# Centred tokens transposed beside spread roots, x loaded in two halves, and the first casts reordered

## What was changed

The first norm works by halves of two chunks, and x comes in two loads. In both norms VectorE now only subtracts the mean (`centre`); TensorE transposes the centred tokens and, by a second pair of transposes, spreads the roots over all partitions (`spread_root`); ScalarE copies the centred half to SBUF, and VectorE multiplies it there with the spread roots in PSUM (`normalise`). The second half of the first norm's transposes sits between the up matmuls. `project_value_bias`, with its wait for `late_loaded`, stands ahead of the second norm's transposes on TensorE, and the copy of its row ahead of the second norm's copies on ScalarE. The query casts are done by halves of 64 queries around the first key cast, the second key stack follows the first scores, and the first three units' scores come in another order. The warm-up matmuls are 2 and 3, where they were 7, 3 and 4. (Left out below: semaphore names and the counts that follow from the new order.)

```diff
@@ -59,7 +59,7 @@
 W_BUFS = 3
-WARM_NORM, WARM_SPLIT, WARM_END = (7, 3), 4, 2
+WARM_NORM, WARM_END = (2, 3), 2
 def seat(h):
...
@@ -182,7 +182,7 @@
-        xn4 = [w[0][:, 0, NC * i:NC * i + NC, :] for i in range(2)]
+        xc4 = [w[0][:, 0, NC * i:NC * i + NC, :] for i in range(2)]
         xnT = [w[0][:, 1, 0:NC, :].rearrange("p m t -> p (m t)"), xn2T[:]]
         hT = w[0][:, 3].rearrange("p (i m) t -> p i (m t)", m=NC)
...
@@ -215,6 +215,13 @@
             return ps_x[:, 1024:1536] if G < NC - 1 else ps_s[:, 3 * COLS:4 * COLS]
+        def norm_banks(i, hf):
+            if i == 0:
+                return ps_x[:, 512 * hf:512 * hf + HALF_S], ps_x[:, 512 * (2 + hf):512 * (2 + hf) + HALF_S]
+            return ps_s[:, HALF_S * hf:HALF_S * (hf + 1)], ps_s[:, S * (1 + 2 * hf):S * (1 + 2 * hf) + HALF_S]
         def post(G, i, n=P):
             if G == NC - 1:
...
@@ -294,18 +303,25 @@
         LATER = [slice(P, 2 * P), slice(2 * P, S)]
         N_STORED = 16 * 3 * PARTS
-        def cast_queries(copy, share, of_heads):
-            rows = slice(HALF * share, HALF * share + HALF)
-            src = ps_x[rows].rearrange("r (h q) -> r h q", h=H)
+        def cast_queries(copy, share, of_heads, units):
+            rows, q = slice(HALF * share, HALF * share + HALF), slice(HALF * units, HALF * units + HALF)
+            src = ps_x[rows].rearrange("r (h q) -> r h q", h=H)[:, :, q]
             if of_heads:
-                return copy(qh[rows, 0].rearrange("r (a hp) q -> r hp a q", hp=2)[:, share],
+                return copy(qh[rows, 0, :, q].rearrange("r (a hp) q -> r hp a q", hp=2)[:, share],
                             src.rearrange("r (a hp) q -> r hp a q", hp=2)[:, share])
-            return copy(qq[rows, 0].rearrange("r h (q two) -> r two h q", two=2)[:, share],
+            return copy(qq[rows, 0, :, q].rearrange("r h (q two) -> r two h q", two=2)[:, share],
                         src.rearrange("r h (q two) -> r two h q", two=2)[:, share])
-        K_SHARE = [4, 6]
+        FIRST_SCORED = [(0, 0), (1, 0), (0, 1), (2, 0), (1, 1), (2, 1)]
+        def place(t, pair):
+            return FIRST_SCORED.index((t, pair)) + 1 if t < 3 else 2 * t + pair + 1
+        K_SHARE = [4, 4]
         def cast_keys(copy, share, hf):
...
@@ -332,7 +348,8 @@
         @block.sync
         def _(sp):
-            sp.dma_start(x_in, x_t).then_inc(x_loaded, 16)
+            for hf in range(2):
+                sp.dma_start(x_in[:, 2 * hf:2 * hf + 2], x_t[:, 2 * hf:2 * hf + 2]).then_inc(x_loaded[hf], 16)
             for loads, loaded in ((cst_loads, cst_loaded), (up_loads, up_loaded), (relk_loads, relk_loaded), (down_loads, down_loaded),
                                   ([(stk_f, stk)], stk_loaded), (qkv_loads, qkv_loaded), (tv_loads, tv_loaded), (late_loads, late_loaded)):
                 for dst, src in loads:
...
@@ -366,10 +383,17 @@
             def transpose_half(i, hf):
                 for m in (2 * hf, 2 * hf + 1):
-                    pe.wait_ge(xn_made, NC * i + m + 1)
-                    bank = ps_s[:, HALF_S * hf:HALF_S * hf + HALF_S] if i else ps_x[:, 512 * hf:512 * hf + HALF_S]
-                    mm = pe.transpose(bank[:, P * (m % 2):P * (m % 2) + P], xn4[i][:, m, :], ident)
+                    pe.wait_ge(xc_made, NC * i + m + 1)
+                    mm = pe.transpose(norm_banks(i, hf)[0][:, P * (m % 2):P * (m % 2) + P], xc4[i][:, m, :], ident)
                 mm.then_inc(transposed, 1)
+            def spread_root(i, hf):
+                pe.wait_ge(rstds, 2 * i + hf + 1)
+                for m in (2 * hf, 2 * hf + 1):
+                    mm = pe.transpose(norm_banks(i, hf)[1][:, P * (m % 2):P * (m % 2) + P],
+                                      rstd4[:, m:m + 1].to_broadcast([P, P]), ident)
+                mm.then_inc(rstd_known, 1)
             def warm(n, bank):
...
@@ -408,7 +432,7 @@
                 pe.wait_ge(late_loaded, 16 * N_LATE)
-                pe.matmul(ps_s[:, S:S + P], bv_sb[:].to_broadcast([P, P]), wo_sb[:],
+                pe.matmul(ps_x[:, S:S + P], bv_sb[:].to_broadcast([P, P]), wo_sb[:],
                           start=True, stop=True).then_inc(bias_row_done, 1)
             def project_values():
...
@@ -423,8 +447,8 @@
                 if j == 0 and g > 0 and 0 in chunks:
                     pe.wait_ge(q_ready[g], 64)
                 for c in chunks:
-                    if c % 2 == 0:
-                        at_least(pe, evacuated, 2 * t + c // 2 - 1)
+                    if c % 2 == 0 and t > 0:
+                        pe.wait_ge(evacuated, place(t - 1, c // 2))
                     bank = ps_s[:, COLS * c:COLS * c + COLS]
                     for a in range(H // 2):
                         pe.matmul(bank[:, 2 * UQ * a:2 * UQ * (a + 1)], k2[:, a, P * c:P * c + P],
...
@@ -561,19 +585,16 @@
             pe.wait_ge(zeros_set, 1)
-            pe.wait_ge(cst_loaded, 16)
-            for hf in range(2):
-                transpose_half(0, hf)
-            pe.wait_ge(up_loaded, 16 * len(up_loads))
-            for hf in range(2):
+            def first_up(hf, half):
                 pe.wait_ge(xnT_made, hf + 1)
-                for i in range(NC):
+                for i in (2 * half, 2 * half + 1):
                     mm = pe.matmul(ps_s[:, HALF_S * (NC * hf + i):HALF_S * (NC * hf + i + 1)], w1_sb[:, P * i:P * i + P],
                                    xnT[0][:, HALF_S * hf:HALF_S * (hf + 1)], start=True, stop=True)
-                    if i % 2 == 1:
-                        mm.then_inc(up_done, 1)
-            pe.wait_ge(down_loaded, 16 * len(down_loads))
-            for hf in range(2):
+                mm.then_inc(up_done, 1)
+            def first_down(hf):
                 pe.wait_ge(relu_done, hf + 1)
                 for m in (2 * hf, 2 * hf + 1):
                     for i in range(NC):
...
@@ -581,42 +602,68 @@
                                        hT[:, i, P * m:P * m + P], w2_sb[:, i, :], start=(i == 0), stop=(i == NC - 1))
                 mm.then_inc(down_done, 1)
-            pe.wait_ge(qkv_loaded, 16 * len(qkv_loads))
-            for hf in range(2):
-                warm(WARM_NORM[hf], ps_x[:, S * hf:S * hf + S])
-                transpose_half(1, hf)
+            def project_first_queries():
+                pe.wait_ge(xnT_made, 3)
+                pe.matmul(ps_s[:, S:S + HALF_S], wq_sb[:], xnT[1][:, 0:HALF_S], start=True, stop=True).then_inc(q_done, 1)
+            def project_keys(hf):
                 pe.wait_ge(xnT_made, 2 + hf + 1)
-                if hf == 0:
-                    pe.matmul(ps_s[:, S:S + HALF_S], wq_sb[:], xnT[1][:, 0:HALF_S], start=True, stop=True).then_inc(q_done, 1)
                 pe.matmul(ps_s[:, S * (2 + hf):S * (2 + hf) + HALF_S], wk_sb[:],
                           xnT[1][:, HALF_S * hf:HALF_S * (hf + 1)], start=True, stop=True).then_inc(k_done, 1)
+            pe.wait_ge(cst_loaded, 16)
+            transpose_half(0, 0)
+            spread_root(0, 0)
+            pe.wait_ge(up_loaded, 16 * len(up_loads))
+            first_up(0, 0)
+            transpose_half(0, 1)
+            spread_root(0, 1)
+            first_up(0, 1)
+            first_up(1, 0)
+            first_up(1, 1)
+            pe.wait_ge(down_loaded, 16 * len(down_loads))
+            first_down(0)
+            first_down(1)
+            pe.wait_ge(qkv_loaded, 16 * len(qkv_loads))
+            project_value_bias()
+            warm(WARM_NORM[0], ps_x[:, 0:S])
+            transpose_half(1, 0)
+            spread_root(1, 0)
+            warm(WARM_NORM[1], ps_x[:, 0:S])
+            project_first_queries()
+            project_keys(0)
+            transpose_half(1, 1)
+            spread_root(1, 1)
             pe.wait_ge(stk_loaded, 16)
             pe.wait_ge(x1_made, 2)
-            for i in range(PARTS):
-                stack_queries(i)
+            pe.wait_ge(bias_row_made, 1)
+            stack_queries(0)
+            stack_queries(1)
+            project_keys(1)
+            stack_queries(2)
             pe.wait_ge(q_left, 1)
             pe.wait_ge(k_left, 2)
-            project_value_bias()
-            warm(WARM_SPLIT, ps_s[:, 0:S])
-            pe.wait_ge(bias_row_made, 1)
             stack_keys(0)
+            pe.wait_ge(tr_step, TR_STEPS)
             pe.wait_ge(q_cast_act, 2)
             pe.wait_ge(q_cast_dve, 2)
-            stack_keys(1)
-            pe.wait_ge(tr_step, TR_STEPS)
             pe.wait_ge(k_cast_act, 1)
             pe.wait_ge(k_cast_dve, 1)
             scores(0, (0, 1))
+            pe.wait_ge(q_cast_act, 4)
+            pe.wait_ge(q_cast_dve, 4)
+            stack_keys(1)
+            scores(1, (0, 1))
             pe.wait_ge(k_cast_act, 2)
             pe.wait_ge(k_cast_dve, 2)
             scores(0, (2, 3))
-            scores(1, (0, 1))
             project_later_queries()
+            scores(2, (0, 1))
             scores(1, (2, 3))
             turn(0)
-            scores(2, (0, 1))
             scores(2, (2, 3))
```

(97 more changed lines are left out.)

## The program it belongs to

```python
x = x + 0.5 * ffn(layernorm(x), W1, b1, W2, b2)
x = x + attn(layernorm(x), Wq, bq, Wk, bk, Wv, bv, Wo, bo, rel_k, rel_v)
x = x + 0.5 * ffn(layernorm(x), W1, b1, W2, b2)

# x: (8, 512, 128) float32, 16 heads of 8, relative positions clipped to +-128
layernorm(x) = (x - mean(x)) / sqrt(var(x) + 1e-5)
ffn(h)  = relu(h @ W1 + b1) @ W2 + b2                      # 128 -> 512 -> 128
scores  = (q @ k.T + q . rel_k[clip(key - query)]) / sqrt(8)
out     = softmax(scores) @ v + softmax(scores) . rel_v[clip(key - query)]
attn(x) = out @ Wo.T + bo
```

## Where the time went without the edit

| what | us |
|---|---|
| median of 3 runs | 139.15 |
| the profiled execution's own time | 138.75 |
| its span (core 3; all cores 135.0 to 136.6) | 136.6 |
| busy: PE, DVE, ACT, POOL | 121.8, 109.0, 92.1, 27.0 |
| first FFN's up matmuls start, their busy time | 8.68, 6.09 |
| first FFN's down matmuls start, their busy time | 14.60, 3.73 |
| second norm: first query projection starts | 20.59 |
| first scores start | 28.65 |
| busy in 36 to 60 us: PE, DVE, ACT (of 24.0) | 23.54, 23.71, 21.10 |
| busy in 60 to 90 us: PE, DVE, ACT (of 30.0) | 30.00, 29.24, 25.17 |

### Profiler output for the unedited kernel

The page is one execution under the profiler, slowest core; times in us unless marked ns, Lnnn a source line. Parts: engine busy times, 40 slices in busy tenths (PEclk is TensorE's granted clock), DMA queues, the critical chain, the costliest instruction groups (busy, mean ns, idle before and its releaser), DMA issues.

```text
span 136.6 us, 6553 instructions; the slowest of 8 cores (135.0 to 136.6 us)
## 1 busy us (share of the span) xinstructions
PE 121.8 (89%) x2998; PEld 105.9 (78%) x2998; DVE 109.0 (80%) x162; ACT 92.1 (67%) x126; POOL 27.0 (20%) x48
## 2 busy tenths in 40 slices
PE   0079988789989999999999999999999989999863
PEld 0067955477979999898999988989989979898552
DVE  6396175956699999999999998999999899733531
ACT  3024916877977998995797789839996628931150
POOL 8567024600780000000000000106000420000230
PEclk9999999999999999999999999999999999999999
DMA  3898611444987163013112000000000000000001
GB/s 90 209 251 323 212 31 33 107 103 112 157 251 178 36 153 57 5 43 82 38 37 49 5 5 0 5 5 5 0 24 5 7 0 5 19 10 5 0 0 38
DMA packets 20378, 9.20 MB, mean 67 GB/s; under 512 B 14208, under 2 KB 19968, under 8 KB 20224
## 3 DMA queue, kind: packets, MB, share of 16 engines
q1 hardware_dynamic: 20352, 8.80, 26.1%
HBM read 6.17 MB, written 2.62 MB: 64 GB/s over the span
## 4 chain that ended last, share of the span: by engine, by line
PE 69%; DVE 15%; issue 4%; ACT 4%; POOL 3%; DMA 3%; DVEq 0%; ACTq 0%; POOLq 0%
PE ps_s L437 12%; PE ps_s L430 9%; PE ps_x L479 7%; PE ps_x L501 6%; PE ps_x L459 5%; PE ps_s L571 4%; PE ps_x L451 4%; DMA weights<-x 3%; DVE mtmp L1057 3%; PE ps_x L580 3%; PE ps_s L479 3%; PE ps_x L515 2%; PE ps_s L442 2%; ACT weights L752 2%; DVE weights L1081 2%
## 5 line engine op out<-in xcount | busy, mean ns | idle before, releaser
L752 ACT COPY weights<-ps_s 128x1024 f32<-128x1024 f32 x32 | 32.1, 1021 | 8.9 <-PE ps_s L437 5.8
L1081 DVE TENSOR_TENSOR weights<-weights,mb 128x2048 f32<-128x2048 f32 (+1 forms) x17 | 36.8, 2171 | 0.0
L760 ACT ACTIVATE weights<-weights 128x2048 f32<-128x2048 f32 (+1 forms) x17 | 30.9, 1820 | 2.2 <-DVE weights L1081 2.2
L437 PE MATMUL ps_s<-qq,tr 128*128 128x32 bf16 x640 | 26.2, 194 | 0.0
L430 PE MATMUL ps_s<-qh,k 128*128 128x64 bf16 x512 | 25.5, 193 | 0.7 <-DVE k L314 0.5
L430 PEld LDWEIGHTS ps_s<-qh,k 128*128 128x128 bf16 x512 | 21.0, 98 | 3.9 <-issue 1.1
L437 PEld LDWEIGHTS ps_s<-qq,tr 128*128 128x128 bf16 x640 | 22.4, 100 | 0.0
L1057 DVE TENSOR_TENSOR mtmp<-weights 128x1024 f32<-128x1024 f32 x15 | 19.1, 1276 | 0.4 <-ACT weights L752 0.3
L1338 POOL TENSOR_TENSOR rstd<-var,minus_half 128x1 f32<-128x1 f32 x4 | 3.2, 788 | 77.0 <-DVE var L1108 77.0
L766 ACT COPY mb<-ps_x 128x512 f32<-128x512 f32 x16 | 9.4, 589 | 4.1 <-PE ps_x L459 4.0
L501 PE MATMUL ps_x<-weights,tv 128*32 128x64 f32 x640 | 12.2, 221 | 0.0
(11 more groups left out here) (152 smaller groups left out, 180.2 us busy)
## 6 DMA issues: line engine op xcount, KB each, us to landing
tv<-relv_ext SPq DMA_DIRECT2D x1, 1536.0 KB, 11.2
qq<-stack_q SPq DMA_DIRECT2D x6, 256.0 KB, 4.5
stack_q<-weights SPq DMA_DIRECT2D x6, 192.0 KB, 3.4
qh<-stack_q SPq DMA_DIRECT2D x6, 128.0 KB, 3.3
weights<-stk SPq DMA_DIRECT2D x1, 576.0 KB, 6.2
stack_q<-weights SPq DMA_DIRECT2D x6, 96.0 KB, 2.7
w_sb<-w SPq DMA_DIRECT2D x2, 256.0 KB, 3.9
stack_q<-weights SPq DMA_DIRECT2D x3, 128.0 KB, 2.8
```

The lines of the kernel that those rows point to most:

```text
L437: mm = pe.matmul(cols[:, :, q:q + 2], tr[:, j0:j0 + P], qq[:, g % 2, :, UQ * j + q:UQ * j + q + 2], start=False, stop=(q == UQ - 2), skip_ ...
L752: act.copy(dst, src).then_inc(evacuated, 1)
L760: act.activation(v, v, ACT.Exp, scale=SCALE).then_inc(exped, 1)
L1081: dve.tensor_tensor(v, v, m, ALU.subtract).then_inc(shifted, 1)
```

## Forecast, written ahead of the run

One start-up chain bounds the kernel up to the first scores, then nearly saturated TensorE and VectorE. 139.15 us plus 1.4 (first scores late, net of casts) plus 0.4 (key stack) gives about 140.9 us, range 138.5 to 142.2 us.

## Timing with the edit

The kernel now needs 4.6% more time.

The changed kernel took 145.47 us (median of 4 runs, 145.02 to 145.79), the kernel before 139.33 us beside it (139.09 to 139.54): ratio 1.046, with a 95% interval of 1.0423 to 1.0496. The forecast was 140.9 us and at most 142.2 us.

The account below looks back on a forecast made before the run.

Parts of the forecast that it names:

- the right sign: Whole kernel: slower than before, chance 0.71; within 0.3% 0.08; faster 0.21.
- The wait for the late loads: TensorE, value bias ahead of second norm: asks near 17.6 us, stands until 20.4 us, or 20.9 with one more issue.
- The first query projection: Start-up on TensorE, behind the value bias and second norm's transposes: starts about 2.6 us late.
- The first norm's gain: Up matmuls start about 1.5 us earlier; after added transposes about 0.7 us is left at the down matmuls' end.
- The casts by halves: Ahead of the first key cast only half of each query cast remains: about 1.2 us goes before first scores.
- The key stack and the order of the first scores: Between first scores on TensorE: second key stack, 0.83 us, formerly hidden, costs some 0.4 us; new order unpriced.
- two more head pairs of a cast: VectorE takes two more head pairs of the second key cast; no cost given.
- The rival, that the late loads land before TensorE asks: Start-up queue: loads land early, 0.7 us and some cast gain remain, about 138.3 us; faster given 0.21.

## Looking back

### Why the forecast had the right sign and missed the size

The main cause of the slowdown is one moved wait. The value bias needs the last loads on the queue, and the change puts it, with its wait, ahead of the second norm's transposes on an engine that works in order. In the changed kernel TensorE stood 4.5 us for them on the slowest core, until they landed at 21.0 us. With the value bias alone put back behind the second norm the changed kernel took 141.89 us instead of 145.47 us (ratios to the kernel before 1.0215 and 1.046), and the kernel before with nothing but the value bias moved early took 143.01 us against 138.72 us (ratio 1.0282).

The forecast had this wait, with the right sign and nearly the right length. What failed is one term, and two costs were left out. The second key stack between the first scores stood in the sum at 0.4 us and the new order of those scores at nothing, where the stretch of scores grew by 1.9 us at full clock and 2.4 us on the slowest core. The half rate behind the stand was left out (measured 1.2 us), and so was anything at the end of the kernel, where the slowest core lost 1.7 us.

Point by point:

- **The wait for the late loads.** The forecast had TensorE ask near 17.6 us and stand until 20.4 or 20.9 us. The stand held: TensorE asked at 16.7 us and stood until 21.0 us on the slowest core. The landing time was partly luck, as two errors cancelled: the last issue stood 1.7 us later (13.9 us against 12.2 us) and its flight was 7.1 us, not 8.2 us. The first query projection came 3.9 us later than before, against a forecast of 2.6 us. Most of that difference is the clock: from the value bias to that projection it took 3.4 us here, and 2.0 us on the three cores whose clock stayed full there.
- **The clock was left out.** After the stand the granted clock was 0.58 over 21 to 25 us, which is half rate (1.2 GHz) for most of it; two warm matmuls took 1.06 us instead of 0.59 us. With 14 more warm matmuls through the stand the clock held there, and from the value bias to the first scores it took 9.19 us instead of 10.38 us. Within the changed kernel the same stretch took 10.3 to 10.5 us on the five cores that fell to half rate and 9.2 us on the three that did not. That 1.2 us is missing in the sum. The Trainium skill, "TensorE: Matmul & The Clock Gate", section "What's actually happening", has 1.2 GHz as the state after idleness; the trace agrees, with TensorE busy 0.00 of 4.00 us ahead of the fall.
- **The first norm's gain was booked at the wrong place.** The forecast kept 0.7 us at the end of the down matmuls. They did start 1.65 us earlier (12.95 us against 14.60 us), but the first residual started at 16.51 us against 16.59 us. The changed norm starts VectorE's work on the relative keys at 10.70 us instead of 8.00 us, in among GpSimd's instructions: a cast of 0.29 us took 2.83 us. Before, a later instruction of the same work met them and took 1.49 us, against 0.48 us after the change, but VectorE then still had 4.02 us to spare ahead of the residual. By the Trainium skill, "SBUF — State Buffer", section "Who interferes with whom", a VectorE cast can take a port pair that it shares with GpSimd, as a lock where the later one fully blocks. The trace agrees in kind: the cast began at 10.70 us, 0.32 us after GpSimd's addition, and ended at 13.53 us, though not with that addition (11.65 us) but 0.15 us after the run of memsets behind it.
- **The casts by halves.** The forecast took 1.2 us off ahead of the first scores. That held: with the value bias late, the first scores came at 26.7 us with the half casts and at 28.0 us with full casts and both key stacks ahead (medians of 8 cores), 1.3 us apart.
- **The key stack and the order of the first scores were priced at 0.4 us and cost 1.9 us at full clock.** The forecast set the 0.4 us against TensorE's 0.83 us for the key stack; it named two more head pairs of a cast for VectorE without a price, and gave the new order of scores none. With the value bias late, the late key stack with the old order took 142.04 us (1.0226) and the new order with the early key stack 143.71 us (1.0357). What the traces point to is the second pair of chunks of the first 32 queries (unit 0): ScalarE's copy of their scores ends the wait of VectorE's first whole maximum, and VectorE is busy 23.71 of 24.0 us from 36 to 60 us. Before, that maximum began 3.61 us after the first scores; with the key stack late it began 5.95 us after, with the new order 6.33 us after, with both 6.34 us after, all on cores at full clock. The stretch from first to last content scores was 75.7, 77.7, 77.5 and 77.6 us. The two parts do not add up, and each delays the same maximum. That the maximum carries the loss is read from the traces and not shown: no run moved it by itself, and 5.95 us went with a slightly longer stretch than 6.33 us. With both undone (value bias late) the stretch was 75.7 us again and the kernel stood at ratio 1.0096 (140.1 us of 138.81 us).
- **The rival, that the late loads land before TensorE asks,** did not happen: on all eight cores TensorE stood for them, 2.0 to 4.5 us, the value bias started at 19.1 to 21.4 us, and the first query projection of the profiled run came at 21.1 to 24.5 us, against 19.0 to 20.6 us before.
- **The rest of the chip.** On the slowest core 1.7 us more came after the last content scores (33.9 us against 32.2 us), in code that the change does not touch. Four of eight cores of the changed kernel had a low clock near the end and one of eight before; a core without it took 32.2 to 32.6 us here too. The metric takes the slowest core. In the profiled run the slowest core without it had a span of 142.6 us against 143.5 us, so of the 1.7 us at most 0.9 us went into the slowest span. Why more cores fall there is open; no run isolates it.

The sum by the traces: 2.9 us ahead of the first scores (3.9 us at the query projection, less about 1 us), 2.4 us in the scores (1.9 us as at full clock, the rest with the half rate), 1.7 us at the end, for 6.9 us of span and 6.1 us of median time. The forecast had 1.4 us, 0.4 us and nothing. Without the moved wait 2.15% are still lost, so the rest of the change does not pay either; without the changed casts, key stack and order as well, it stands at 1.0096 (1.0056 to 1.0136). The fewer warm matmuls (2 and 3 in place of 7, 3 and 4) may be why the clock falls around or behind the first scores (24 to 38 us) on most cores of the changed kernel and of every kernel built on it. In the kernel before it does not, and with its value bias early only ahead of the first scores. That wasn't tried by itself.

### What to carry to other kernels

On an engine that works in order, a wait placed earlier is a bet on when its semaphore is reached: look up the last load behind it, issue time plus flight, and compare it with the moment at which the engine will newly ask. A stand of some microseconds on TensorE costs its own length and can cost the half rate after it (1.2 us here, on five of eight cores). When first results are pulled forward, follow the consumer that is saturated (here VectorE's first maximum) and not only the first matmul: casts by halves won 1.3 us at the first scores, and the 1.9 us that the scores took longer behind them was more.

### What the runs showed of the hardware that was not expected

- A VectorE cast of 128x257 float32 to bfloat16 in SBUF took 0.29 us alone and 2.1 to 3.0 us on 13 of 24 cores of three kernels (the changed one, the one with the value bias late, and that with the early key stack and old order), over several GpSimd instructions in a row and not only the one that ran when it began: on 12 of the 13 it came free only 0.14 to 0.16 us behind the last of them. Where the cast began 0.05 us before GpSimd's addition (core 3 of the changed kernel), it took 0.29 us and the next two VectorE instructions took 1.37 and 1.67 us instead of 0.43 and 0.35 us.
- Keeping TensorE busy with warm matmuls through the stand held the clock there, but it fell in the stretch after it, so the total did not change (145.32 us and 145.47 us).
- The same last 32 us of code took 32.0 to 32.6 us on cores at full clock and 33.7 to 34.1 us on cores with a low clock near the end, in the kernel before and the changed one.
- SyncE's issues of the same four small loads took from 0.44 to 1.44 us each over the eight cores of the kernel before, and 0.44 to 1.15 us after. The last of them left at 11.5 to 14.9 us before and at 12.1 to 15.4 us after, so one core of each kernel does not tell what the change did to the queue.
